# A conv-attention block on 8 cores: VectorE's order around tile 6 of the first batch

## The edit

`v_low(0, 2)` (the low part of v's third chunk) goes forward to behind `read_var(1)`, ahead of the reciprocal of tile 1. Behind the row maximum of tile 6 the turning of tile 5 comes first, then `turned_low(0, 5)` (pt_lo of unit 0), the reciprocal of tile 6, and only then `v_low(0, 3)` and `u_add(1, 0)`.

```diff
                 turn(0, 0)
                 row_max(0, 1)
                 read_var(1)
+                v_low(0, 2)
                 invert(0, 1)
                 for s in range(2, 5):
                     row_max(0, s)
@@
                 invert(0, 5)
                 turn(0, 4)
                 row_max(0, 6)
+                turn(0, 5)
+                turned_low(0, 5)
+                invert(0, 6)
                 v_low(0, 3)
-                turn(0, 5)
                 u_add(1, 0)
-                invert(0, 6)
-                v_low(0, 2)
-                turned_low(0, 5)
                 row_max(0, 7)
                 turned_low(0, 6)
                 u_add(1, 1)
```

## The computation

```python
def _L0_conv_ref(x, Wq, bq, Wk, bk, Wv, bv, rel_h, rel_w):
    b, c, w, h = x.shape                       # 32, 256, 32, 32
    n = w * h                                  # 1024
    xf = x.reshape(b, c, n)
    q = einsum('oc,bcn->bon', Wq, xf) + bq
    k = einsum('oc,bcn->bon', Wk, xf) + bk
    v = einsum('oc,bcn->bon', Wv, xf) + bv
    content_content = einsum('bci,bcj->bij', q, k)
    rel = (rel_h + rel_w).reshape(c, n)
    content_position = einsum('cp,bcj->bpj', rel, q)
    attention = softmax(content_content + content_position, axis=-1)
    return einsum('bcj,bij->bci', v, attention).reshape(b, c, w, h)

x = x + _L0_conv_ref(_gn(x), ...)              # _gn: normalisation over 16 groups
```

## The kernel as it stood

| | |
|---|---|
| time, median of 2 runs | 259.49 us (252.95 and 266.04) |
| the profiled execution's own time | 251.67 us |
| its span on the slowest core (core 1) | 249.9 us |
| spans of the cores | 246.6 to 249.9 us |
| granted clock, cores 0 to 7 | 0.993, 0.993, 1.000, 1.000, 1.000, 1.000, 1.000, 0.991 |
| busy: PE, VectorE, ScalarE, GpSimd | 96%, 72%, 55%, 27% |
| DMA queue 1, share of 16 engines | 46.3% |
| share of the chain that ended last: PE, VectorE, GpSimd | 55%, 17%, 9% |

### Its profile

The page is one execution under the profiler, slowest core; times in us unless marked ns, Lnnn a source line. Parts: engine busy times, 40 slices in busy tenths (PEclk is TensorE's granted clock), DMA queues, the critical chain, the costliest instruction groups (busy, mean ns, idle before and its releaser), DMA issues.

```text
span 249.9 us, 3184 instructions; the slowest of 8 cores (246.6 to 249.9 us)
## 1 busy us (share of the span) xinstructions
PE 240.5 (96%) x1193; PEld 201.8 (81%) x1193; DVE 180.8 (72%) x279; ACT 137.2 (55%) x182; POOL 68.3 (27%) x61
## 2 busy tenths in 40 slices
PE   7998999969999999999999999999999999999995
PEld 5687888847888888888878887888888888888994
DVE  1699869798788729696899729696859656968521
ACT  2076659877254464576466464576647566575300
POOL 2022699322026981022026981021022000000000
PEclk9999999997999999999999999999999999999999
DMA  6971306847800901809370910809380928085041
GB/s 152 279 205 34 141 0 139 192 76 195 240 4 4 211 37 13 232 18 214 71 214 5 208 41 13 215 29 209 71 215 17 214 50 230 6 182 156 1 126 42
DMA packets 17076, 29.38 MB, mean 118 GB/s; under 512 B 4002, under 2 KB 4260, under 8 KB 17060
## 3 DMA queue, kind: packets, MB, share of 16 engines
q1 hardware_dynamic: 17056, 29.17, 46.3%
q10 hardware_dynamic: 4, 0.00, 0.0%
HBM read 9.24 MB, written 4.19 MB: 54 GB/s over the span
## 4 chain that ended last, share of the span: by engine, by line
PE 55%; DVE 17%; POOL 9%; DMA 6%; issue 5%; ACT 5%; SPq 2%; DVEq 0%; ACTq 0%; POOLq 0%
PE scores L536 18%; PE sums L564 7%; PE sums L566 7%; PE sums L565 7%; DVE pt_lo L958 4%; POOL front L1185 3%; POOL rstd L1180 3%; DMA front<-in_x 3%; DMA pt_raw<-blocks 3%; DVE neg_max L974 2%; PE scores L523 2%; DVE blocks L969 2%; SPq L298 2%; ACT probs L735 2%; DVE local L838 2%
## 5 line engine op out<-in xcount | busy, mean ns | idle before, releaser
L735 ACT ACTIVATE probs<-scores,neg_max 128x1024 f32<-128x1024 f32 x32 | 35.6, 1114 | 39.7 <-DVE neg_max L974 39.5
L958 DVE TENSOR_TENSOR pt_lo<-pt_raw,pt_hi 128x1024 fp32r<-128x1024 f32 x28 | 38.6, 1378 | 14.4 <-ACT pt_hi L726 14.4
L564 PE MATMUL sums<-pt_hi,v_hi 128*128 128x512 f32 x112 | 45.1, 403 | 2.9 <-DVE pt_lo L958 2.9
L969 DVE STREAM_TRANSPOSE blocks<-probs 128x1024 f32<-128x1024 f32 x30 | 37.3, 1242 | 13.9 <-ACT probs L742 13.6
L974 DVE TENSOR_REDUCE neg_max<-scores 128x1 f32<-128x1024 f32 x32 | 38.9, 1215 | 11.4 <-PE scores L536 9.8
L566 PE MATMUL sums<-pt_hi,v_lo 128*128 128x512 f32 x112 | 44.4, 396 | 0.0
L565 PE MATMUL sums<-pt_lo,v_hi 128*128 128x512 f32 x112 | 44.3, 396 | 0.0
L1195 POOL TENSOR_TENSOR u_lo<-u_sum,u_hi 128x512 fp32r<-128x512 f32 x14 | 18.1, 1295 | 90.4 <-ACT u_hi L704 90.3
L742 ACT ACTIVATE probs<-probs,row_inv 128x1024 f32<-128x1024 f32 x31 | 35.7, 1152 | 11.0 <-DVE row_inv L979 11.0
L726 ACT ACTIVATE pt_hi<-pt_raw 128x1024 fp32r<-128x1024 f32 x28 | 29.2, 1050 | 10.9 <-issue 8.4
L536 PE MATMUL scores<-z_hi,u_hi 128*128 128x512 f32 x112 | 34.7, 391 | 0.0
(11 more groups left out here) (139 smaller groups left out, 373.5 us busy)
## 6 DMA issues: line engine op xcount, KB each, us to landing
pt_raw<-blocks SPq DMA_DIRECT2D x60, 256.0 KB, 4.5
resid<-in_x SPq DMA_DIRECT2D x8, 512.0 KB, 5.4
out<-resid SPq DMA_DIRECT2D x7, 512.0 KB, 5.5
front<-in_x SPq DMA_DIRECT2D x4, 512.0 KB, 9.2
front<-in_x SPq DMA_DIRECT2D x2, 1024.0 KB, 6.8
out<-resid SPq DMA_DIRECT2D x4, 128.0 KB, 2.0
wq_sb<-in_L_conv_Wq SPq DMA_DIRECT2D x1, 256.0 KB, 6.9
wk_sb<-in_L_conv_Wk SPq DMA_DIRECT2D x1, 256.0 KB, 7.6
```

Source lines behind the costliest of these rows:

```text
L564: pe.matmul(sums[:, c, :], v_hi[:, t, w], pt_hi[:, slot, j, :], start=(t == 0), stop=False)
L735: act.activation(probs[:, s % 2, :].rearrange("p (q t r) -> p q t r", q=QUADS, r=Q32) if by_move else probs[:, s % 2, :], scores[s % 2][:] ...
L958: dve.tensor_tensor(lo, of_tiles(pt_raw[:, h], 2 * quarter), hi.bitcast(F32), ALU.subtract).then_inc(pt_lo_done, 1)
L969: dve.transpose(blocks[:, slot, :, :, at], probs[:, s % 2, :].rearrange("p (q t r) -> p q t r", q=QUADS, r=Q32)).then_inc(turned, 1)
```

## Measured

The kernel needs nearly the same time, 0.49% less.

The changed kernel takes 251.41 us in the median, beside 252.30 us for the kernel before. The ratio of the two is 0.9951, 95% interval 0.9932 to 0.9970: about 1.2 us faster, between 0.8 and 1.7 us by the interval. Both medians are over all executions, with the disturbed ones of 264 us and more (266.04 among the first two of before); the ratio leaves those out, and without them the medians are 251.94 and 251.05 us.

What follows compares the result with a forecast made beforehand. TensorE was taken as the bound where the change acts, but for one hole. 252.3 us less 0.8 for the shorter hole less 0.3 for half clock on the slowest core gave about 251.2 us, range 249.3 to 253.6.

Steps and rivals of the forecast that it cites:

- this start: The time the forecast subtracts from: 252.3 us, between 251.67 us of the profiled run and 252.95 us timed.
- The hole moves and shrinks: TensorE's 2.38 us wait before the first product of sums moves to the u chunk, shrinking by 0.8 us, not 2.4.
- The u chunk: On TensorE ahead of the products of sums: starts near 53.8 us after v_lo of chunk 3, takes 1.36 us.
- the second product: On TensorE, wants pt_lo of unit 1 at 57.9 us and waits for nothing.
- pt_lo of unit 1: On VectorE, ends near 57.4 us, with u_add coming 1.6 us later than before.
- late pt_lo: pt_lo of unit 0 on VectorE: started at 53.58 us, took 2.24; afterwards 51.85 to 53.05, 1.2 us, before GpSimd has any u_sum.
- the early v_lo of chunk 2: On VectorE, lands near 34 us, where VectorE waits 1.18 us, so it was called free.
- Half clock: Matmuls behind the hole step at 0.43, not 0.227 us, some 1.7 us lost; a shorter hole may save 0.3 us mean.

## Review

### Why the prediction was right

**The main cause.** Behind score tile 7 of the first batch TensorE has work without a gap but for one wait, and that wait got 0.8 us shorter: in the median of the cores at full clock from 2.47 to 1.65 us. Over the cores at full clock the time from the end of score tile 7 of batch 0 to the first matmul of batch 1 went from a median of 9.54 to 8.77 us, and the spans of such cores, over all executions, from 248.0 to 247.1 us (the two medians are from two comparisons). The kernel went from 252.30 to 251.41 us, ratio 0.9951 (0.9932 to 0.9970), where 251.2 us had been forecast from 252.3. That this start, taken between two early times of 251.67 and 252.95, met the median of 22 executions is luck.

**The hole moves and shrinks.** The prediction said that pt_lo of unit 0 (the low part that the first product of `sums` needs) would no longer be the last thing waited for. In its place it put v_lo of chunk 3: reading that chunk frees the stage bank for a u chunk that TensorE runs ahead of the first product, and VectorE now does so too late. It is so: the wait of 2.38 us for pt_lo became one of 1.82 us for v_lo on the slowest cores (2.4 to 2.8 on seven cores before, 1.5 to 1.9 on all cores after), and the first product then starts without a wait. The u chunk was put at 1.36 us and took 1.49 on the cores at full clock (behind the wait its first matmul took 0.50 us and not 0.39), a miss of 0.13 us. Nor did the second product wait: pt_lo of unit 1, which the prediction had near 57.4 us, ended at 57.2 on the slowest core. With v_lo of chunk 3 put ahead of pt_lo, in VectorE's own wait of 0.55 us, the wait for the bank fell to about 0.1 us, one of 0.54 us for unit 1 was left, and the kernel took 248.78 us, ratio 0.9892 (0.9861 to 0.9923). That run shows that the bank, and not the arrival of pt_raw, kept the change from gaining more.

**Two causes of the late pt_lo.** In the kernel before it both started late, behind other work of VectorE, and took 2.24 us. It was priced at 1.2 us once GpSimd's u_lo was out of the way, and took 1.23 us. What the prediction did not say is that overlap alone does not make it slow: whoever starts first keeps its own length, and the other waits. On core 0 of the kernel before, where both started at 52.55 us, pt_lo took 1.22 us and u_lo 2.37. The Trainium skill, page "SBUF — State Buffer", section "SBUF: two separate sides", says that VectorE (in an operation with two SBUF inputs) and GpSimd (in one that reads SBUF) take a shared pair of ports as an exclusive lock: the one that starts first holds it for the whole instruction and the other blocks. The traces agree: pt_lo started 0.10 us behind a u_lo of 1.27 us and took 2.24 us; started 0.49 us ahead of it, it took 1.21 us and u_lo 1.87. In each of these the second takes its own length and what is left of the first, less 0.1 us. The changed kernel has the race once more, with pt_lo of unit 1: it started 0.90 us behind a u_lo of 1.29 us and took 1.47.

**Which part of the change earns it.** The prediction called the early v_lo of chunk 2 free, which is right for its cost: VectorE still waited 0.58 us behind it. It also worked out one sum for both parts and did not ask what either would do alone. The reordering alone measured 0.9961 (0.9932 to 0.9990), the same as the whole change within the intervals. Moving only v_lo of chunk 2 forward, with v_lo of chunk 3 and the bank left as they were, measured 0.9887 (0.9852 to 0.9921) and 248.71 us: pt_lo starts 0.6 us earlier, wins the race against u_lo, and no bank is held back. The order of the change thus gives away 0.84 us of stretch (8.77 against 7.93 us) that its first line alone would have won.

**Half clock.** The prediction put 0.3 us for the slowest core escaping a stretch at half clock. Matmuls of 128x512 step at 0.427 us in such a stretch, where the granted clock is 0.50, and at 0.227 us outside it, and it costs a core 1.5 to 1.8 us here (the prediction had 1.7). With the wait shortened from about 2.5 to 1.7 us, cores with such a stretch in their span (a mean clock of 0.993 or less) fell from 59 of 136 to 22 of 120, yet in 13 of 15 executions the slowest was still among them. The direction of the term is borne out, its size is not: the whole gain is 0.8 to 1.7 us by its interval and the shorter wait alone is worth 0.8, so the runs do not tell 0.3 us from nothing. With the waits at 0.5 to 1.1 us none of 80 cores had such a stretch. The two kernels of that kind (only v_lo of chunk 2 moved forward; the changed order with v_lo of chunk 3 ahead of pt_lo) gained 2.9 and 2.8 us, where the waits alone account for 1.7 (spans of full-clock cores from 248.0 to 246.3). The page "TensorE: Matmul & The Clock Gate" of the Trainium skill (section "Part 1: The HAM clock gate") says that this gate lets through either the whole clock or half of it; the two levels of the granted clock seen here, 1.00 and 0.50, agree. The counts (59 of 136, 22 of 120, 0 of 80, and 9 of 88 with the reordering alone), and that four of the five such stretches in the profiled traces lie right behind this wait, speak for the shorter wait as what keeps the clock up. That it is the cause stays argued: no run added or took away idle time with all else equal.

**What stays open.** With only v_lo of chunk 2 moved forward TensorE still waits 0.73 to 1.06 us for pt_lo. Moving u_add behind pt_lo as well, in that order, was not tried.

### What to carry to other kernels

Before an operation is moved forward on an engine that works in order, list what every operation that it overtakes sets free: here a 0.6 us subtraction guarded a bank that TensorE needed ahead of the product one wanted to speed up. Try the parts of a reordering one by one; one moved line gained 1.1% and the whole 0.5%. Where an operation is suddenly twice its usual length, look at what GpSimd started just ahead of it: a shift of 0.6 us turned the race here on seven cores.

### What the runs showed of the hardware

- Between a VectorE subtraction of two SBUF tensors and one on GpSimd the one that starts first runs at its own length and the other waits for the rest of it. They took 1.27 and 2.24 us, 1.22 and 2.37 us, 1.21 and 1.87 us (the unhindered one first), with VectorE starting 0.10 us behind, at the same time, and 0.49 us ahead.
- One wait of TensorE of 1.4 to 2.8 us amid dense work was followed by a stretch at half clock on 4 of 23 cores in three traces, costing 1.5 to 1.8 us each; waits of 0.5 to 1.1 us were followed by none on 16 cores, nor one of 1.24 us on core 0 of before. Since the kernel's time is that of the slowest of eight cores, what fewer than half of the cores showed (59 of 136, 22 of 120, 9 of 88) was in 17 of 17, 13 of 15 and 7 of 11 executions.
